# Quantised cross attention: the next queries spread in four parts, and projections rounded without operands from memory

## The chip, the cores and the metric

One core of a Trainium2 chip runs the whole program in one launch. The metric is the device time of one execution in microseconds (us). Five engines work side by side, each through its own list of instructions in order: TensorE (PE, with its weight loads as PEld), VectorE (DVE), ScalarE (ACT), GpSimd (POOL) and SyncE (SP, which issues transfers). They are held together by semaphores only.

## The reference

Inputs are 32 batch items of 56 query tokens with 128 features, and for each item a context of 1500 rows of 128 features. Four layers follow: a linear attention, an ordinary self and cross attention, a full attention, and a quantised layer. The change lies in the cross attention of the last, which is this (16 heads of 8 features, `SCALE` is 1/sqrt(8)):

```python
def _fq(x, delta, zp, n_bits):
    xi = _round_ste(x / delta) + zp
    xq = jnp.clip(xi, 0.0, 2.0 ** n_bits - 1.0)
    return (xq - zp) * delta
...
q, k, v = x @ wq, ctx @ wk, ctx @ wv          # split into heads
sim = einsum('bhid,bhjd->bhij', _fq(q, dq, 128.0, 8), _fq(k, dk, 128.0, 8)) * SCALE
attn = softmax(sim)
out = einsum('bhij,bhjd->bhid', _fq(attn, dw, 0.0, 8), _fq(v, dv, 128.0, 8))
return out @ wo + bo
```

So queries, keys, values and the softmax's weights are all divided by a step, rounded, clipped to 8 bits and used as integers.

## The kernel before

`quantised_cross_attention` handles one batch item after the other. Per item, the 16 heads' 56 queries make 896 columns, cut into seven groups of 128, and the 1500 keys are two halves of 750 or twelve groups of 125. A **step** n (one call of `step` per engine and item, driven by `sweep`) consists of seven **rounds** t = 0 to 6, and works on three items at once:

- Item n is projected. In rounds 0, 1, 2 PE makes 500 columns of keys each (`project`, L1754), in rounds 4, 5, 6 four groups of values each (L1759), all into one PSUM bank `pp`. ACT divides by the step and adds `ROUND` (1.5 x 2^23, which rounds a float32 to an integer): L1836, with a bias and a scale that it reads per partition from memory (`m.round`, `m.rdelta`). PE may write `pp` anew only when ACT has read it. GpSimd clips (L1713) and subtracts `ROUND` into bfloat16: `ki` or `vi` (L1722). The value write of round 5 (k = 4) waits until PE has weighed 8 of the 12 key groups with the older contents of that buffer (L1718).
- Item n-1 is scored. In each round, and for each half h, PE multiplies one group of the spread queries `qb` with the integer keys (`score`, L1770), ACT takes the exponential and sums it up (L1825), GpSimd adds the two halves' sums and multiplies with the weights' step (`total`, L1738). A score needs the exponential of the round before out of the same PSUM half (L1768). DVE inverts the total (L1854) and makes the rounded weights `ph` (L1861). Three rounds later PE transposes them (`turn`, L1783) and DVE copies the result out, clipped, as `pt` (L1847).
- Item n-2 is weighed: PE multiplies the values with the turned weights, key groups 0 to 5 in round 4 and 6 to 11 in round 6 (`weigh`, L1794); DVE masks and sums the heads' blocks (L1889, L1893).

**Spread queries**: the 56 queries of an item, repeated for each of 16 heads and multiplied with a mask that keeps a head's 8 features: 128 x 896 numbers, written by GpSimd into one of two buffers `qb` (L1729). In the kernel before this is one instruction at the head of GpSimd's step n, ahead of the total of round 0 (of item n-1). PE asks for it ahead of the first score of that item (L1766), one step later.

Each engine's order is that of the code: within a round PE does score, turn, score, turn, then the projection, then the weighing; ACT two exponentials, then the rounding; GpSimd the total, then clip and write; DVE copy, invert, copy, weights. The stage ahead, `tokens_l3_cross` (L1601), makes the normalised queries with PE, ACT and DVE; GpSimd has no work in it. The reciprocals `m.rdelta` of the steps have been made long before (L808). All engines meet at a barrier between stages.

Of the kernel before, what the change touches and what calls it, by code (L numbers as in the profile page):

```python
# [5 lines left out]
ALU = mybir.AluOpType  # L6
ACT = mybir.ActivationFunctionType
# [5 lines left out]
B, NQ, NK, D = 32, 56, 1500, 128  # L13
H, DH = 16, 8
# [4 lines left out]
KP, NJ = 125, 12  # L19
HQ = H * NQ  # L20
NT = HQ // 128
# [3 lines left out]
ROUND = 12582912.0  # L25
# [10 lines left out]
def tokens(n):  # L36
    return bass.ds(n * NQ, NQ)
# [1563 lines left out]
def tokens_l3_cross(nc, m, first_c3):  # L1601

    with ExitStack() as ctx:
        sb, ps, sem = memory(nc, ctx, "t4_")
        bank = ps("bank", [128, 8, BANK])
        qr, qc = sb("qr", [128, TOK]), sb("qc", [128, TOK], BF16)
        n5 = Norm(sb, sem, "n5", m.x, m.h, m.eps5, m.ln2g, m.ln2b)
        scaled, o_done, x_ready, q_done, q_rounded, q_clipped, q_out = (
            sem(s) for s in ("scaled", "o_done", "x_ready", "q_done", "q_rounded", "q_clipped", "q_out"))
        with nc.Block() as block:  # L1610
            @block.sync
            def _(sp):
                first_c3.load_turned(sp)

            @block.tensor
            def _(pe):
                for c in range(NCH):
                    pe.wait_ge(scaled, c + 1)
                    pe.matmul(bank[:, 4 + c, 0:CH], m.a1wo[:, :], m.att[:, cols(c)], start=True, stop=True
                              ).then_inc(o_done, 1)  # L1620
                norm_pe(pe, m, n5, bank, x_ready)
                for c in range(NCH):
                    pe.wait_ge(n5.normed, c + 1)
                    pe.matmul(bank[:, c, 0:CH], m.a2wq[:, :], m.h[:, cols(c)], start=True, stop=True
                              ).then_inc(q_done, 1)

            @block.scalar
            def _(act):
                norm_act(act, m, n5, bank)
                for c in range(NCH):  # L1630
                    act.wait_ge(q_done, c + 1)
                    act.activation(qr[:, cols(c)], bank[:, c, 0:CH], ACT.Identity, bias=m.round[:, 0:1],
                                   scale=m.rdelta[:, 4:5]).then_inc(q_rounded, 1)

            @block.vector
            def _(dve):
                for c in range(NCH):
                    dve.tensor_scalar(m.att[:, cols(c)], m.att[:, cols(c)], m.oscale[:, 0:1], None, ALU.mult
                                      ).then_inc(scaled, 1)
                for c in range(NCH):  # L1640
                    dve.wait_ge(o_done, c + 1)
                    dve.scalar_tensor_tensor(out=m.x[:, cols(c)], in0=bank[:, 4 + c, 0:CH], scalar=m.a1bo[:, 0:1],
                                             in1=m.x[:, cols(c)], op0=ALU.add, op1=ALU.add).then_inc(x_ready, 1)
                dve.wait_ge(x_ready, NCH)
                norm_dve(dve, m, n5, bank)
                for c in range(NCH):
                    dve.wait_ge(q_rounded, c + 1)
                    quantise(dve, m.qi[:, cols(c)], qr[:, cols(c)], qc[:, cols(c)], q_clipped, c + 1, q_out)
# [3 lines left out]
def quantised_cross_attention(nc, m, ctx_turned, first_c3):  # L1652
# [4 lines left out]
    with ExitStack() as ctx:  # L1657
# [2 lines left out]
        W = NK + 4  # L1660
        HALF = NK // 2
        PROJECT = (0, 1, 2, 4, 5, 6)
        WEIGH = {4: (0, 6), 6: (6, NJ)}
        TURN_LAG = 3
        E_BUFFERS = 4
# [25 lines left out]
        with nc.Block() as block:  # L1691
            @block.sync
            def _(sp):
                def step(n, p, live):
                    if live(2):
                        sp.wait_ge(proj_done, 6 * (n - 1))
                        sp.dma_start(ct[p][:, :], ctx_turned[bass.ds(n, 1)].rearrange("o d k -> (o d) k")
                                     ).then_inc(ctx_loaded[p], 16)
                sweep(sp, step, 0)

            @block.gpsimd
            def _(pool):
                for t in range(E_BUFFERS):
                    pool.memset(ph[t][:, NK:W], 0.0).then_inc(set_once, 1)

                def clip(n, p, k, live):

                    i = 6 * n + k
                    rows, width = (128, 500) if k < 3 else (KP, 512)
                    if k >= 2 or live(1):  # L1710
                        pool.wait_ge(proj_ready, i - 1)
                    wait_apart(pool, proj_rounded, i + 1, beat)
                    pool.tensor_scalar(clamped[k % 2][0:rows, 0:width], rounded[k % 2][0:rows, 0:width],  # L1713
                                       ROUND + 127.0, ROUND - 128.0, ALU.min, ALU.max).then_inc(proj_clamped, 1)
                    if k < 3 and live(2):
                        pool.wait_ge(s_done, 2 * NT * (n - 1))
                    if k >= 3 and live(2):
                        pool.wait_ge(weighed, NJ * (n - 2) + 4 * (k - 2))  # L1718
                    wait_apart(pool, proj_clamped, i + 1, beat)
                    out = (ki[p][:, 500 * k:500 * k + 500] if k < 3 else  # L1720
                           vi[p][:, 4 * (k - 3):4 * (k - 3) + 4, :].rearrange("p j c -> p (j c)"))
                    pool.tensor_scalar(out, clamped[k % 2][0:rows, 0:width], -ROUND, 1.0, ALU.add, ALU.mult  # L1722
                                       ).then_inc(proj_ready, 1)

                def step(n, p, live):
                    if live(0):
                        if live(2):
                            pool.wait_ge(s_done, 2 * NT * (n - 1))
                        pool.tensor_tensor(qb[p][:, :].rearrange("p (h q) -> p h q", h=H),  # L1729
                                           m.qi[:, tokens(n)].rearrange("p (o q) -> p o q", o=1)  # L1730
                                           .to_broadcast([128, H, NQ]),
                                           m.mask_head[:, :].rearrange("p (h o) -> p h o", o=1)
                                           .to_broadcast([128, H, NQ]), ALU.mult).then_inc(q_spread, 1)
                    for t in range(NT):
                        if live(1):
                            i = NT * (n - 1) + t
                            wait_apart(pool, exped, 2 * i + 2, beat)
                            pool.tensor_scalar(total[:, t:t + 1], half[:, t, 0:1], half[:, t, 1:2], m.delta[:, 7:8],  # L1738
                                               ALU.add, ALU.mult).then_inc(totalled, 1)
                        if live(0) and t in PROJECT:  # L1740
                            clip(n, p, PROJECT.index(t), live)
                sweep(pool, step, 1)

            @block.tensor
            def _(pe):
# [17 lines left out]
                def score(a, p, t, h, first):  # L1763
                    if t == 0 and h == 0:
                        pe.wait_ge(proj_ready, 6 * a + 3)
                        pe.wait_ge(q_spread, a + 1)  # L1766
                    if t or not first:
                        pe.wait_ge(exped, 2 * NT * a + 2 * t + h - 1)  # L1768
                    for k in range(2):
                        last = pe.matmul(sp_[:, 2 * h + k, 0:375], qb[p][:, 128 * t:128 * t + 128],  # L1770
                                         ki[p][:, HALF * h + 375 * k:HALF * h + 375 * k + 375],
                                         start=True, stop=True)
                    last.then_inc(s_done, 1)
# [42 lines left out]
            def _(act):  # L1816
                def step(n, p, live):
                    for t in range(NT):
# [10 lines left out]
                        if live(0) and t in PROJECT:  # L1829
                            k = PROJECT.index(t)  # L1830
                            i = 6 * n + k
                            act.wait_ge(proj_done, i + 1)
                            if k >= 2 or live(1):
                                act.wait_ge(proj_clamped, i - 1)
                            rows, width, d = (128, 500, 5) if k < 3 else (KP, 512, 6)
                            act.activation(rounded[k % 2][0:rows, 0:width], pp[0:rows, 0:width], ACT.Identity,  # L1836
                                           bias=m.round[0:rows, 0:1], scale=m.rdelta[0:rows, d:d + 1]
                                           ).then_inc(proj_rounded, 1)
                sweep(act, step, 1)

            @block.vector
# [361 lines left out]
```

## Time and profile before

| | |
|---|---|
| time, median of 3 runs | 2035.3 us (2030.79 to 2040.44) |
| the profiled execution's own time | 2035.82 us |
| its span, first to last instruction | 2034.1 us |
| mean granted clock of TensorE | 0.924 of full speed |
| PE busy | 1744.9 us (86%) |
| DVE busy | 1398.0 us (69%) |
| ACT busy | 1293.3 us (64%) |
| POOL busy | 985.9 us (48%) |

The changed stage runs from about 1378 us to 1975 us of the span. Times below are in us from the start of the span, durations in us unless marked ns. A row of a timeline is an instruction, or several alike in a row: start, length, engine, line, operation, output <- inputs, shapes, count, and in square brackets how long the engine had been idle and whose result ended that. A busy time can contain a wait for a shared resource. Matmuls are pipelined and overlap, so the distance between two starts tells more than a length.

### The profile page before, as it was taken

What the parts mean: (1) busy time and instruction counts of PE and PEld (TensorE: products, weight loads), DVE (VectorE), ACT (ScalarE), POOL (GpSimd) and SP (SyncE); (2) the same over time, 40 slices, a digit from 0 to 9 for tenths busy, and PEclk for the clock granted to TensorE, in tenths of its full rate; (3) what the DMA queues carried; (4) which work ended last, traced back from release to release, by engine and by line L of the source; (5) the groups of instructions that cost most, each with busy time, mean ns of one, the idle gap of its engine ahead of it and who ended that gap; (6) DMA issues with size and microseconds to landing.
All of it is one profiled execution on the core that took longest, in us unless ns stands there. A gap on an engine that the chain in (4) does not pass through costs nothing. (4 is left out here: it accounts for less than half of the span.)

```text
span 2034.1 us, 58894 instructions
## 1 busy us (share of the span) xinstructions
PE 1744.9 (86%) x21268; PEld 1159.9 (57%) x21268; DVE 1398.0 (69%) x2198; ACT 1293.3 (64%) x2286; POOL 985.9 (48%) x1143
## 2 busy tenths in 40 slices
PE   7986776889999999998788886568999999999988
PEld 6963442556665666666445553334666666666654
DVE  6766866667676666766323336974888888888873
ACT  4433343767777777776433334336999999999963
POOL 4725504445545454543000003516888888888840
PEclk9988886999999999999898887567999999999989
DMA  7620002334444444443227740000111111111100
GB/s 293 225 77 1 0 31 56 82 95 92 100 92 100 96 95 102 91 100 75 100 92 308 307 185 0 0 31 31 47 46 35 40 45 45 45 45 32 43 1 19
DMA packets 48980, 168.00 MB, mean 83 GB/s; under 512 B 14992, under 2 KB 15504, under 8 KB 48912
## 3 DMA queue, kind: packets, MB, share of 16 engines
q1 hardware_dynamic: 48912, 167.09, 27.1%
q8 instruction: 44, 0.72, 0.1%
q14 instruction: 24, 0.20, 0.0%
HBM read 129.25 MB, written 0.92 MB: 64 GB/s over the span
## 5 line engine op out<-in xcount | busy, mean ns | idle before, releaser
L1179 DVE TENSOR_REDUCE c_part<-c_mxp 128x2 f32<-128x1000 f32 x288 | 345.6, 1200 | 146.1 <-PE c_mxp L1055 145.8
L1123 ACT ACTIVATE c_e<-c_stp 125x896 f32<-125x896 f32 x384 | 346.4, 918 | 124.8 <-PE c_stp L1072 119.9
L1825 ACT ACTIVATE c_e<-c_sp,alpha 128x750 f32<-128x750 f32 x448 | 392.2, 892 | 17.4 <-PE c_sp L1770 17.4
L1861 DVE TENSOR_SCALAR c_ph<-c_e,c_inv 128x1500 f16<-128x1500 f32 x224 | 249.1, 1112 | 0.1
L1847 DVE TENSOR_SCALAR c_pt<-c_tp 125x768 bf16<-125x768 f16 x448 | 244.9, 549 | 3.2 <-PE c_tp L1783 1.1
L1783 PE MATMUL c_tp<-ident_h,c_ph 128*128 128x128 f16 x2688 | 224.6, 220 | 21.0 <-DVE c_pt L1847 18.9
L1783 PEld LDWEIGHTS c_tp<-ident_h,c_ph 128*128 128x128 f16 x2688 | 178.2, 98 | 106.7 <-DVE c_pt L1847 60.8
L1770 PE MATMUL c_sp<-c_ki,c_qb 128*128 128x375 bf16 x896 | 218.8, 326 | 10.3 <-ACT c_e L1825 9.8
L979 POOL TENSOR_TENSOR c_qs<-c_topt,pack_ 7x384 f16<-7x384 f16 (+1 forms) x128 | 68.5, 553 | 290.0 <-DVE c_topt L1193 287.5
L1090 PE MATMUL c_pvp<-c_e,c_vx 125*32 125x168 f32 (+1 forms) x6144 | 174.9, 262 | 1.0 <-ACT c_e L1123 1.0
L1836 ACT ACTIVATE c_rounded<-c_pp,round,rdelta 128x500 f32<-128x500 f32 (+1 forms) x192 | 149.1, 776 | 36.1 <-PE c_pp L1759 22.0
L1090 PEld LDWEIGHTS c_pvp<-c_e,c_vx 125*32 125x32 f32 x6144 | 145.8, 110 | 22.9 <-ACT c_e L1123 1.2
L1713 POOL TENSOR_SCALAR c_clamped<-c_rounded 128x500 f32<-128x500 f32 (+1 forms) x192 | 136.2, 709 | 36.8 <-ACT c_rounded L1836 16.6
L1072 PE MATMUL c_stp<-c_qs,c_ks 64*128 64x112 f16 x3072 | 134.6, 210 | 3.3 <-ACT c_e L1123 2.2
L1055 PE MATMUL c_mxp<-c_kh,c_qb 64*128 64x500 f16 x576 | 113.1, 389 | 24.8 <-DVE c_part L1179 13.1
L1072 PEld LDWEIGHTS c_stp<-c_qs,c_ks 64*128 64x128 f16 x3072 | 103.4, 95 | 49.3 <-issue 25.5
L1025 PE MATMUL c_pp<-c_ct,pack_ 128*128 128x500 f32 x192 | 111.7, 665 | 17.2 <-DMA c_ct<-in_ctx_turned 8.2
L1722 POOL TENSOR_SCALAR c_ki<-c_clamped 128x500 bf16<-128x500 f32 x96 | 115.3, 1201 | 17.3 <-issue 15.8
L1038 PE MATMUL c_pp<-pack_,c_ct 128*125 128x128 f32 x768 | 111.2, 289 | 8.1 <-ACT c_kf L1134 0.5
L1770 PEld LDWEIGHTS c_sp<-c_ki,c_qb 128*128 128x128 bf16 x896 | 69.0, 98 | 83.6 <-ACT c_e L1825 46.4
L210 PE MATMUL l_kvp<-l_cn,l_phi 125*128 125x129 f32 x768 | 97.9, 286 | 19.4 <-DVE l_phi L251 19.4
L974 POOL TENSOR_TENSOR c_kl<-c_kf,c_kh 128x500 f16<-128x500 f32 x96 | 109.3, 1139 | 8.0
(246 smaller groups left out, 3272.4 us busy)
## 6 DMA issues: line engine op xcount, KB each, us to landing
c_ct<-in_ctx_turned SPq DMA_DIRECT2D x64, 750.0 KB, 4.2
l_cn<-in_ctx_rows SPq DMA_DIRECT2D x32, 774.0 KB, 4.3
f_cn<-in_ctx_rows SPq DMA_DIRECT2D x32, 774.0 KB, 5.5
c_ks<-c_kh SPq DMA_DIRECT2D x512, 46.9 KB, 2.1
f_ct<-in_ctx_turned SPq DMA_DIRECT2D x32, 750.0 KB, 6.9
c_ks<-c_kl SPq DMA_DIRECT2D x256, 46.9 KB, 2.1
pack_<-in_pack SPq DMA_DIRECT2D x4, 946.0 KB, 8.7
x_<-in_x_turned SPq DMA_DIRECT2D x1, 896.0 KB, 7.5
```

The source lines that it names most:

```text
L1072: last = pe.matmul(stp[:, 2 * (j % 2) + half, 112 * g:112 * g + 112], ks[p][r:r + 64, g, KP * j:KP * j + 128], qs[p][r:r + 64, 112 * g:112 ...
L1090: last = pe.matmul(pvp[q:q + 32, c:c + width], vx[p][:, j, g, :], e[:, j % (2 * GROUP), NQ * h:NQ * h + width], start=(j == 0 and g < 4), ...
L1123: act.activation(e[:, j % (2 * GROUP), :].rearrange("p (a c) -> p a c", a=2), stp[0:KP, 2 * (j % 2):2 * (j % 2) + 2, 0:448], ACT.Exp, scal ...
L1179: dve.reduce_max(part[:, t:t + 5:4, k:k + 1], mxp[:, 0:2, 0:500], axis=AX.X).then_inc(piece_max, 1)
L1713: pool.tensor_scalar(clamped[k % 2][0:rows, 0:width], rounded[k % 2][0:rows, 0:width], ROUND + 127.0, ROUND - 128.0, ALU.min, ALU.max).the ...
L1722: pool.tensor_scalar(out, clamped[k % 2][0:rows, 0:width], -ROUND, 1.0, ALU.add, ALU.mult).then_inc(proj_ready, 1)
L1770: last = pe.matmul(sp_[:, 2 * h + k, 0:375], qb[p][:, 128 * t:128 * t + 128], ki[p][:, HALF * h + 375 * k:HALF * h + 375 * k + 375], start ...
L1783: last = pe.transpose(tp[:, h, 128 * k:128 * k + 128], ph[t % E_BUFFERS][:, KP * j:KP * j + 128], m.ident_h[:, :])
L1825: act.activation(e[t % E_BUFFERS][:, HALF * h:HALF * h + HALF] .rearrange("p (k c) -> p k c", k=2), sp_[:, 2 * h:2 * h + 2, 0:375], ACT.Ex ...
L1836: act.activation(rounded[k % 2][0:rows, 0:width], pp[0:rows, 0:width], ACT.Identity, bias=m.round[0:rows, 0:1], scale=m.rdelta[0:rows, d:d ...
L1847: dve.tensor_scalar(pt[p][:, 6 * h:6 * h + 6, 128 * t:128 * t + 128], tp[0:KP, h, 0:6 * 128].rearrange("p (j c) -> p j c", j=6), HALF_ROUN ...
L1861: dve.tensor_scalar(ph[t % E_BUFFERS][:, 0:NK], e[t % E_BUFFERS][:, :], inv[:, t:t + 1], HALF_ROUND, ALU.mult, ALU.add).then_inc(p_ready, 1)
```

## The change

Three edits, all for the quantised cross attention:

1. The spread of item n is no longer one instruction at the head of GpSimd's step. It is cut by heads into four instructions of 4 heads (224 columns) each, which stand in rounds 2, 3, 5 and 6 of the same step, behind that round's total and ahead of that round's clip. PE's first score waits for all four.
2. ACT's rounding uses `Copy` with an immediate bias, without scale: no operand per partition.
3. So that the division by the step is still done, the weights `m.a2wk` and `m.a2wv` are multiplied once with the reciprocal step, by GpSimd, in the stage ahead.

```diff
@@ tokens_l3_cross
+            @block.gpsimd
+            def _(pool):
+                for weight, d in ((m.a2wk, 5), (m.a2wv, 6)):
+                    pool.tensor_scalar(weight[:, :], weight[:, :], m.rdelta[:, d:d + 1], None, ALU.mult
+                                       ).then_inc(per_step, 1)
@@ quantised_cross_attention
+        SPREAD = (2, 3, 5, 6)
@@ gpsimd
                 def step(n, p, live):
-                    if live(0):
-                        if live(2):
-                            pool.wait_ge(s_done, 2 * NT * (n - 1))
-                        pool.tensor_tensor(qb[p][:, :].rearrange("p (h q) -> p h q", h=H),
-                                           m.qi[:, tokens(n)].rearrange("p (o q) -> p o q", o=1)
-                                           .to_broadcast([128, H, NQ]),
-                                           m.mask_head[:, :].rearrange("p (h o) -> p h o", o=1)
-                                           .to_broadcast([128, H, NQ]), ALU.mult).then_inc(q_spread, 1)
                     for t in range(NT):
                         if live(1):
                             i = NT * (n - 1) + t
                             wait_apart(pool, exped, 2 * i + 2, beat)
                             pool.tensor_scalar(total[:, t:t + 1], half[:, t, 0:1], half[:, t, 1:2], m.delta[:, 7:8],
                                                ALU.add, ALU.mult).then_inc(totalled, 1)
+                        if live(0) and t in SPREAD:
+                            if t == SPREAD[0] and live(2):
+                                pool.wait_ge(s_done, 2 * NT * (n - 1))
+                            h = H // len(SPREAD) * SPREAD.index(t)
+                            some = slice(h, h + H // len(SPREAD))
+                            pool.tensor_tensor(qb[p][:, :].rearrange("p (h q) -> p h q", h=H)[:, some, :],
+                                               m.qi[:, tokens(n)].rearrange("p (o q) -> p o q", o=1)
+                                               .to_broadcast([128, H // len(SPREAD), NQ]),
+                                               m.mask_head[:, some].rearrange("p (h o) -> p h o", o=1)
+                                               .to_broadcast([128, H // len(SPREAD), NQ]), ALU.mult
+                                               ).then_inc(q_spread, 1)
                         if live(0) and t in PROJECT:
                             clip(n, p, PROJECT.index(t), live)
@@ tensor, score
-                        pe.wait_ge(q_spread, a + 1)
+                        pe.wait_ge(q_spread, len(SPREAD) * (a + 1))
@@ scalar
-                            rows, width, d = (128, 500, 5) if k < 3 else (KP, 512, 6)
-                            act.activation(rounded[k % 2][0:rows, 0:width], pp[0:rows, 0:width], ACT.Identity,
-                                           bias=m.round[0:rows, 0:1], scale=m.rdelta[0:rows, d:d + 1]
-                                           ).then_inc(proj_rounded, 1)
+                            rows, width = (128, 500) if k < 3 else (KP, 512)
+                            act.activation(rounded[k % 2][0:rows, 0:width], pp[0:rows, 0:width], ACT.Copy,
+                                           bias=ROUND).then_inc(proj_rounded, 1)
```

## Rows read from the trace of the kernel before

**Rows 1.** Busy us (instructions) by stretch; last columns: granted clock, DMA share, GB/s.

```profile
1640.00:1740.00 100.00, 95.62 (x1086) 67.34 (x1086) 87.80 (x169) 92.37 (x189) 83.10 (x112) 1.00 0.14 46
...
1100.00:1150.00 50.00, 42.63 (x373) 27.19 (x371) 16.69 (x50) 19.77 (x55) 0.00 (x0) 0.90 0.80 311
```

**Rows 2.** Timeline of GpSimd, end of one step: start, length, instruction, idle before.

```profile
1664.54 0.62 POOL L1722 TENSOR_SCALAR c_vi<-c_clamped 125x512 bf16<-125x512 f32 x1 [1.04 <-PE c_op L1794]
1665.14 0.34 POOL L1738 TENSOR_SCALAR c_total<-c_half,pack_ 128x1 f32<-128x1 f32 x1
1665.56 0.61 POOL L1713 TENSOR_SCALAR c_clamped<-c_rounded 125x512 f32<-125x512 f32 x1
...
1666.94 1.69 POOL L1729 TENSOR_TENSOR c_qb<-qi,pack_ 128x896 bf16<-128x896 f32 x1
```

**Rows 3.** The line of the spread: durations ns min/median/max, first and last start.

```profile
L1729 POOL TENSOR_TENSOR c_qb<-qi,pack_ x32: 1683/2026/2369, 1378.7 to 1936.5; 128x896 bf16<-128x896 f32 x28, 128x896 bf16<-128x896 bf16 x4
```

**Rows 4.** Waits, 1450 to 1936: who waited, total us, times, longest.

```profile
DVE c_inv L1854 <- POOL c_total L1738: 48.5, 94, 1.4
...
POOL c_vi L1722 <- PE c_op L1794: 27.9, 27, 1.0
```

**Rows 5.** Timeline of TensorE, one step from its first score.

```profile
1663.93 0.76 PE L1794 MATMUL c_op<-c_pt,c_vi 125*32 125x224 bf16 x24
1664.69 0.49 PE L1770 MATMUL c_sp<-c_ki,c_qb 128*128 128x375 bf16 x2
...
1666.01 1.06 PE L1754 MATMUL c_pp<-c_ct,pack_ 128*128 128x500 f32 x2
1666.91 0.48 PE L1770 MATMUL c_sp<-c_ki,c_qb 128*128 128x375 bf16 x2
...
1673.73 0.49 PE L1770 MATMUL c_sp<-c_ki,c_qb 128*128 128x375 bf16 x2 [0.36 <-ACT c_e L1825]
...
1674.60 0.49 PE L1770 MATMUL c_sp<-c_ki,c_qb 128*128 128x375 bf16 x2
1675.25 0.51 PE L1783 MATMUL c_tp<-ident_h,c_ph 128*128 128x128 f16 x6 [0.16 <-DVE c_pt L1847]
1675.60 1.09 PE L1759 MATMUL c_pp<-pack_,c_ct 128*125 128x128 f32 x8
1676.62 0.76 PE L1794 MATMUL c_op<-c_pt,c_vi 125*32 125x224 bf16 x24
1677.31 0.49 PE L1770 MATMUL c_sp<-c_ki,c_qb 128*128 128x375 bf16 x2
...
1679.56 0.48 PE L1770 MATMUL c_sp<-c_ki,c_qb 128*128 128x375 bf16 x2
...
1681.89 0.76 PE L1794 MATMUL c_op<-c_pt,c_vi 125*32 125x224 bf16 x24
```

**Rows 6.** GpSimd by shape, whole span: count, busy us, mean ns, idle before.

```profile
L655 POOL TENSOR_TENSOR s_kb<-ki_,pack_ 128x896 bf16<-128x896 f32 x24 | 40.0, 1686 | 35.0 <-DVE s_pr L783 35.0
L959 POOL TENSOR_TENSOR c_qs<-qst,pack_ 128x448 f16<-128x448 f32 x28 | 26.5, 948 | 7.4 <-POOL c_qs L979 3.7 <-PE c_stp L1072 3.6
```

**Rows 7.** ScalarE by shape, whole span, same columns.

```profile
L1836 ACT ACTIVATE c_rounded<-c_pp,round,rdelta 125x512 f32<-125x512 f32 x96 | 74.8, 779 | 24.3 <-PE c_pp L1759 22.0
...
L1464 ACT ACTIVATE f_pt<-f_tp 125x512 f32<-125x512 f32 x48 | 26.9, 595 | 92.6 <-PE f_tp L1399 92.6
```

**Rows 8.** Timeline of ScalarE in the same step.

```profile
1667.19 0.77 ACT L1836 ACTIVATE c_rounded<-c_pp,round,rdelta 128x500 f32<-128x500 f32 x1
1667.85 0.88 ACT L1825 ACTIVATE c_e<-c_sp,alpha 128x750 f32<-128x750 f32 x1
...
1668.71 0.88 ACT L1825 ACTIVATE c_e<-c_sp,alpha 128x750 f32<-128x750 f32 x1
...
1672.71 0.88 ACT L1825 ACTIVATE c_e<-c_sp,alpha 128x750 f32<-128x750 f32 x1
```

**Rows 9.** Timeline of VectorE, round 0 of that step.

```profile
1665.28 0.55 DVE L1893 TENSOR_REDUCE att<-c_masked 128x224 f32 x1
```

More of the change, by code:

```diff
@@ L1607, in tokens_l3_cross @@
         n5 = Norm(sb, sem, "n5", m.x, m.h, m.eps5, m.ln2g, m.ln2b)
-        scaled, o_done, x_ready, q_done, q_rounded, q_clipped, q_out = (
-            sem(s) for s in ("scaled", "o_done", "x_ready", "q_done", "q_rounded", "q_clipped", "q_out"))
+        scaled, o_done, x_ready, q_done, q_rounded, q_clipped, q_out, per_step = (
+            sem(s) for s in ("scaled", "o_done", "x_ready", "q_done", "q_rounded", "q_clipped", "q_out", "per_step"))
         with nc.Block() as block:
```

## The prediction

> **What bounds the kernel now.** I read four views of the changed stage, the quantised cross attention, in this order. The table by stretches [rows 1] says that no engine has much room there: in 100 us of it TensorE (PE) is busy 95.6, ScalarE (ACT) 92.4, VectorE (DVE) 87.8 and GpSimd (POOL) 83.1 us, at a granted clock of 1.00, the upper level (2.4 GHz). So the step (one batch item, seven rounds t = 0 to 6) is a ring of engines that wait for each other, and a shorter instruction is worth only what the ring lets through. Between the spread at 1666.94 [rows 2] and the last at 1936.5 [rows 3] lie 15 steps: 269.6 / 15 = **17.97 us a step**.
>
> The GpSimd timeline [rows 2] shows the cost that the change is aimed at. The query spread (`c_qb`, L1729) runs between two steps, for 1.69 to 2.37 us [rows 3], and the row total of round 0 comes behind it. DVE's reciprocal needs that total, DVE's in-order copies stand behind the reciprocal, and PE's transposes need the copies: the waits [rows 4] have 48.5 us of DVE for the total in some 27 steps, and the PE timeline [rows 5] a transpose at 1675.25 that could have started at 1674.60 + 0.33 = 1674.93, so 0.32 us late.
>
> The same two views show what I take for decisive. In round 5 GpSimd writes a quarter of the values (`c_vi`, L1722) and waits 1.04 us for PE to have weighed eight of the twelve key groups; it does so in 27 of 27 steps [rows 4]. PE weighs those in round 6, its last work before the next step's first score: the weighing starts at 1663.93 [rows 5], `c_vi` at 1664.54 [rows 2], 0.61 later. So GpSimd's round 6 always begins after PE has all but finished the step. Today nobody on PE waits for what follows; the spread was done a whole step earlier.
>
> **The change part by part.**
> *Scaling two weights once* (two GpSimd multiplies of 128x128 in the stage ahead, where that engine has no work): I count nothing. The cover is that stage, about 20 us of PE, ACT and DVE work in chains; without it the price would be two operations that by the rows for larger tiles [rows 6] take under 1 us each.
>
> *Rounding without operands.* L1836 takes 779 ns for 125x512; L1464, a copy of the same shape out of PSUM with no operand from memory, takes 595 [rows 7]: 0.18 us less, six times a step, 1.1 us of ACT. Its pitch (start to next start) is 0.66 (1667.19 to 1667.85 [rows 8]), so I take 0.66 - 0.19 = 0.47 for the new one. What this brings on PE needs the walk below.
>
> *The spread in four parts.* GpSimd products of this kind take 948 ns for 448 columns and 1686 for 896 [rows 6]: 738 / 448 = 1.65 ns a column on 0.21 us fixed. A part of 224 costs 0.21 + 0.37 = **0.58 us**, four cost 2.32, 0.63 more than one whole. Bounds of a part: a quarter of 1.69, 0.42, if nothing is fixed; and 0.58 + (2.37 - 1.69) = 1.26 if it meets what lengthened half the spreads of before. I take 0.58, as at the place of the last part DVE runs a reduction (1665.28 [rows 9]) and then waits for PE. The Trainium skill ("SBUF — State Buffer", Who interferes with whom) says that VectorE's two-port operations and GpSimd shut each other out for a whole instruction, whoever starts first, and that reductions never do so here; by that rule too the last part runs free and costs 0.58, and the sum stays 2050; parts one and two could each lose a long VectorE operation, off the path.
>
> *The wait that is added to the end of the step.* The fourth part stands in round 6, behind that round's total, hence behind the `c_vi` that waits for PE's weighing. The next item's first score now wants all four parts. PE is in order: behind that score stand all its scores, transposes and projections. From the start of the weighing: 0.61 to `c_vi`, 0.60 for it (1664.54 to 1665.14), 0.42 for the total (to 1665.56) [rows 2], 0.58 for the part and 0.05 to wake PE (an estimate between nothing and the 0.08 between a total's end and the next start): **2.26 us**, where today the score follows after 0.76 (1663.93 to 1664.69 [rows 5]). PE so stands still for 1.50 us in each of 30 steps (items 2 to 31, those with both a next item and a weighing). Part three, in round 5, is put ahead of the 1.04 us wait and costs 0.58: hidden by it. The parts in rounds 2 and 3 delay the totals of round 3 and 4, which the removed spread delayed more.
>
> *What PE gets back.* Call X the time from first score to the weighing of round 6; today 1664.69 to 1681.89 = 17.20 [rows 5]. PE's own pitches: a round without projection 1.32 (1664.69 to 1666.01), a key projection 0.90 (to 1666.91), a value projection ahead of a weighing 1.02, a weighing 0.69, round 5 whole 2.25 (1677.31 to 1679.56). Without any wait X = 3 x 2.22 + 1.32 + (1.32 + 1.02 + 0.69) + 2.25 + 1.32 + 1.02 = 15.60. One wait for ACT remains: round 3 has no projection, so PE reaches round 4 early. The third projection starts at 2 x 2.22 + 1.32 = 5.76, its rounding 1.18 later (1666.01 to 1667.19) at 6.94; ACT by itself gets there at 2.50 + 2 x (0.47 + 2 x 0.86) = 6.88. Exponentials of round 3 at 7.41 and 8.27 (pitch 0.86); the score of round 4 comes 1.02 behind the former (1672.71 [rows 8] to 1673.73 [rows 5]): 8.43 and 9.29, not 7.98. Then 0.66, 1.02, 0.69, 2.25, 1.32, 1.02: X = **16.25**. The same walk with 0.66 for the rounding is bound by ACT (7.26 instead of 6.94, then 7.92) and gives 16.76; today's 17.20 is that plus 0.44, of which 0.32 is the late transpose above. So the walk agrees with the trace of before, and the change wins back 0.44 by punctual totals and 0.51 by the rounding.
>
> **The sum.** A step takes 16.25 + 2.26 = 18.51 us against 17.97: +0.54, times 30 = +16.2 us. In the first item's projections, where projection and rounding alternate, six roundings save 6 x 0.18 = 1.1 us. Net +15.1 us on the profiled execution of 2035.8 us (span 2034.1 and 1.7 around it), which lies 0.5 above the median of 2035.3: **2050 us**. Ends of the unknowns: a part at 0.42 makes 0.16 x 30 = 5 less (2045); at 1.26, 20 more (2071); X at 16.76, if the rounding brings nothing, 15 more (2066).
>
> **The rivals.** 0.5% is 10 us, about what a measurement of this kernel tells from no change.
> (1) *Paid back in full, no change.* ACT's lead from PE's pause could let PE run without any wait: X = 15.60, a step of 17.86, 30 x -0.11 - 1.1 = -4 us: 2031. For it: ACT ends with spare time in the pause. Against: the wait in round 4 hangs on PE's own third projection, not on ACT's lead. Cases between this and the forecast fill 2031 to 2045.
> (2) *Faster, as the description suggests.* If the fourth part were done by the time PE wants it, a step would be 16.25 + 0.76 = 17.01, 30 x -0.96 - 1.1 = -30 us: 2005. For it: 48.5 us of DVE's waits go. It turns on GpSimd passing the round-5 write 1.5 us sooner, and the 27 waits there [rows 4] speak against it.
> (3) *Slower by far.* The last part is shut out by DVE (+0.68 a step, 2071), or late totals persist (X = 17.20 less the rounding's 0.51: 16.69, +0.44 a step, 2064), or PE's pauses cost it its clock: in 1100 to 1150, with PE busy 42.6 of 50 us, the clock granted was 0.90 [rows 1], and a tenth of 15.6 us of PE work a step is +47 us (2097). For it: all three have been seen in this trace. Against: the reduction at that place, and shorter GpSimd pieces.
>
> **How the numbers follow.** The forecast has 0.58; rival 1 with what lies between 0.20; rival 2 0.05; rival 3 0.17. Of the forecast's 0.58 a tenth lies under 2045. Faster by over 0.5% (under 2025): 0.05. Within 0.5%: 0.20 + 0.06 = 0.26. Slower: 0.69. The range, 2036 to 2070, leaves out rival 2, the lower half of rival 1 and the clock case.
>
> **What would show it.** Right: a new PE wait for `c_qb` (L1729's new line) of about 1.5 us ahead of the first score of 30 steps; the wait of DVE for the total of round 0 mostly gone; roundings of 0.59; spread parts of 0.58; a step of 18.5 us; `c_vi` of round 5 still released by PE. Wrong, if PE's first score finds the parts there (rival 2), if X falls under 16 (rival 1), if the parts read 1.2 us or the granted clock falls (rival 3). The step I trust least is X: it adds pitches of one step.

## The result and the profile after

The kernel after takes 2058.84 us (median of 8 runs, 2049.87 to 2067.13), the kernel before beside it on the same chip 2036.37 us (8 runs). The ratio is 1.0103, with a 95% interval of 1.0083 to 1.0122: **slower by 1.0%**, 22.5 us, where 15 were forecast. The profiled execution of after took 2061.5 us, with a span of 2059.7 and a mean granted clock of 0.920 (before: 2034.1 and 0.924).

Of the 25.6 us between the two spans 21.1 lie in the changed stage: from PE's first projection to DVE's last reduction it lasts 1975.1 - 1378.85 = 596.3 us before and 2000.8 - 1383.44 = 617.4 after. The other 4.5 are there already when the stage ahead starts, in code that the change doesn't touch; the executions of one kernel differ by more than that (2049.87 to 2067.13).

The page of after, its busy times and two of its groups (idle before the group and its releaser at the end of the line):

```profile
PE 1739.5 (84%) x21268; PEld 1175.1 (57%) x21268; DVE 1414.9 (69%) x2198; ACT 1258.1 (61%) x2286; POOL 980.8 (48%) x1241
...
L1780 PE MATMUL c_sp<-c_ki,c_qb 128*128 128x375 bf16 x896 | 219.3, 327 | 63.4 <-POOL c_qb L1744 43.8
...
L1846 ACT ACTIVATE c_rounded<-c_pp 128x500 f32<-128x500 f32 (+1 forms) x192 | 114.8, 598 | 24.8 <-PE c_pp L1764 9.3
```

ACT is busy for 35 us less than before, as the shorter rounding intends, and POOL for 5 less, and yet the program is longer. The second line is why: PE's scores now wait 43.8 us for the spread queries `c_qb`, a wait that the kernel before doesn't have. The waits of the steady stretch (1450 to 1960), which answer to [rows 4], with total, times and longest:

```profile
PE c_sp L1780 <- POOL c_qb L1744: 43.8, 28, 1.6
...
DVE c_inv L1863 <- POOL c_total L1737: 14.8, 54, 0.4
POOL c_vi L1729 <- PE c_op L1804: 14.7, 28, 0.6
```

DVE's wait for the totals falls from 48.5 us (51.0 in this longer window) to 14.8, and what remains is 0.3 us at a time. GpSimd's wait for the weighing remains, 0.5 us each instead of 1.0. The new wait is PE's, once per step and 1.6 us long. GpSimd's timeline at the end of a step, as in [rows 2]:

```profile
1677.24 0.55 POOL L1744 TENSOR_TENSOR c_qb<-qi,pack_ 128x224 bf16<-128x224 f32 x1
1677.88 0.61 POOL L1720 TENSOR_SCALAR c_clamped<-c_rounded 125x512 f32<-125x512 f32 x1
1679.01 0.74 POOL L1729 TENSOR_SCALAR c_vi<-c_clamped 125x512 bf16<-125x512 f32 x1 [0.52 <-PE c_op L1804]
1679.75 0.34 POOL L1737 TENSOR_SCALAR c_total<-c_half,pack_ 128x1 f32<-128x1 f32 x1
1680.05 0.55 POOL L1744 TENSOR_TENSOR c_qb<-qi,pack_ 128x224 bf16<-128x224 f32 x1
```

And PE's, as in [rows 5], from one first score to the next:

```profile
1662.15 0.49 PE L1780 MATMUL c_sp<-c_ki,c_qb 128*128 128x375 bf16 x2 [1.57 <-POOL c_qb L1744]
...
1670.58 0.50 PE L1780 MATMUL c_sp<-c_ki,c_qb 128*128 128x375 bf16 x2 [0.32 <-ACT c_e L1835]
...
1678.40 0.76 PE L1804 MATMUL c_op<-c_pt,c_vi 125*32 125x224 bf16 x24
1680.73 0.49 PE L1780 MATMUL c_sp<-c_ki,c_qb 128*128 128x375 bf16 x2 [1.57 <-POOL c_qb L1744]
```

A step is 1680.73 - 1662.15 = 18.58 us (before 17.97). PE's walk from first score to the weighing of round 6 is 1678.40 - 1662.15 = 16.25 (before 17.20); the tail from there to the next first score is 2.33, of which PE stands still for 1.57.

### The profile page after: what moved, and what is told of

Its sections match the earlier page's. It is cut to its first block and busy times, and to the rows that moved or that the text cites. A ratio compares the mean times of both kernels' runs of the same rounds, so it can differ in the third digit from the quotient of the medians.

```text
span 2059.7 us, 58992 instructions
## 1 busy us (share of the span) xinstructions
PE 1739.5 (84%) x21268; PEld 1175.1 (57%) x21268; DVE 1414.9 (69%) x2198; ACT 1258.1 (61%) x2286; POOL 980.8 (48%) x1241
## 5 line engine op out<-in xcount | busy, mean ns | idle before, releaser
L1835 ACT ACTIVATE c_e<-c_sp,alpha 128x750 f32<-128x750 f32 x448 | 393.2, 901 | 84.4 <-PE c_sp L1780 84.4
L1780 PE MATMUL c_sp<-c_ki,c_qb 128*128 128x375 bf16 x896 | 219.3, 327 | 63.4 <-POOL c_qb L1744 43.8
L1870 DVE TENSOR_SCALAR c_ph<-c_e,c_inv 128x1500 f16<-128x1500 f32 x224 | 257.7, 1151 | 0.1
L1793 PEld LDWEIGHTS c_tp<-ident_h,c_ph 128*128 128x128 f16 x2688 | 188.5, 98 | 59.5 <-issue 3.5
L1737 POOL TENSOR_SCALAR c_total<-c_half,pack_ 128x1 f32<-128x1 f32 x224 | 139.1, 621 | 60.8 <-ACT c_e L1835 57.1
L1846 ACT ACTIVATE c_rounded<-c_pp 128x500 f32<-128x500 f32 (+1 forms) x192 | 114.8, 598 | 24.8 <-PE c_pp L1764 9.3
L1720 POOL TENSOR_SCALAR c_clamped<-c_rounded 128x500 f32<-128x500 f32 (+1 forms) x192 | 118.3, 616 | 23.4 <-ACT c_rounded L1846 4.2
```

The costliest lines, as they stand in the source:

```text
L1793: last = pe.transpose(tp[:, h, 128 * k:128 * k + 128], ph[t % E_BUFFERS][:, KP * j:KP * j + 128], m.ident_h[:, :])
L1835: act.activation(e[t % E_BUFFERS][:, HALF * h:HALF * h + HALF] .rearrange("p (k c) -> p k c", k=2), sp_[:, 2 * h:2 * h + 2, 0:375], ACT.Ex ...
L1870: dve.tensor_scalar(ph[t % E_BUFFERS][:, 0:NK], e[t % E_BUFFERS][:, :], inv[:, t:t + 1], HALF_ROUND, ALU.mult, ALU.add).then_inc(p_ready, 1)
```

## The experiments

All edit the kernel after, except e2, which edits the kernel before. Theory A is that of the prediction: the last part closes the step because it stands behind a value write that waits for PE's weighing. The rivals are named with each run. Ratios are to the kernel before, with a 95% interval; steps and pauses (PE's idle time ahead of an item's first score) are read in the steady stretch, around 1650 us. The edits are shown shortened.

### Each half of the change alone: e2 and e3

e2 is the kernel before with the new rounding and the scaled weights:

```diff
-act.activation(rounded, pp, ACT.Identity, bias=m.round, scale=m.rdelta)
+act.activation(rounded, pp, ACT.Copy, bias=ROUND)
+pool.tensor_scalar(weight, weight, m.rdelta, None, ALU.mult)   # stage ahead
```

> The kernel before with the new rounding alone (the spread stays one instruction at the head of the step). Theory A: X falls by the 0.51 us that the rounding's shorter pitch gives where PE waits for ACT, the late totals stay: a step of 17.45, 30 x -0.52 - 1 = -17 us, 2019 us. Rival C (the late totals are what holds the ring, and the rounding is hidden): GpSimd's own round of 2.39 us (total, clip, write) does not get shorter, so 2030 to 2036 us.

2034.70 us, ratio 0.9979 (0.9950 to 1.0008). The step is still about 18.0 us: A's 2019 failed, and C's 2030 to 2036 came. The wait that holds it there is the one of [rows 4], now longer than before (window 1450 to 1950, where the kernel before has 51.0 us in 98 times):

```profile
DVE c_inv L1859 <- POOL c_total L1744: 68.7, 110, 1.4
```

So the shorter rounding alone can't be told from no change: ACT is sooner done, and DVE waits longer for the total behind the undivided spread.

e3 is the kernel after with the old rounding:

> The changed kernel with the rounding of before (bias and scale from memory, no multiplied weights): the split alone. Theory A: X = 16.76 by the walk, plus the tail of 2.33 that the trace after shows: a step of 19.09, 30 x 1.12 = +34 us, 2070 us. Rival C (the rounding brings nothing): as the changed kernel, 2059 us.

2073.18 us, ratio 1.0166 (1.0109 to 1.0223); the step is 18.99 us, as A had it (19.09 and 2070 us). Against the 18.58 of after, the rounding is worth 0.41 us a step where the spread is split. PE's waits show where: ahead of the score of round 4 it waits 0.70 us for ACT, and 0.32 in the kernel after. From first score to the weighing of round 6 e3 takes 16.79 us, where the prediction's walk with the old rounding gives 16.76; in after it is 16.25. So the old rounding costs 0.54 us there, of which a shorter tail to the next first score (2.20 instead of 2.33) gives 0.13 back.

### Moving the last part: e1, e5 and e6

e1 takes the last part out of round 6; e5 and e6 write the same columns in one and in two pieces.

```diff
-SPREAD = (2, 3, 5, 6)
+SPREAD = (1, 2, 3, 5)    # e1
+SPREAD = (3,)            # e5
+SPREAD = (3, 5)          # e6
```

> The changed kernel with the four parts in rounds 1, 2, 3 and 5 instead of 2, 3, 5 and 6, so that the last part stands ahead of the value write that waits for PE, not behind it. Theory A (the place of the last part makes the loss): PE's pause ahead of the first score goes, a step is 16.25 + 0.76 = 17.0 to 17.2 us, some 25 us under the kernel before: 2007 to 2014 us. Rival B (four parts cost GpSimd more work and more collisions with VectorE, wherever they stand): the work is the same, so the time stays near the changed kernel, 2050 to 2060 us, and PE's pauses only move to another line.

2029.09 us, ratio 0.9958 (0.9922 to 0.9994); the step is 17.66. PE no longer waits for `c_qb`, so the place of the last part is what costs the time, and B's 2050 to 2060 falls; but the 2007 to 2014 that A gave don't come either. GpSimd's timeline says why:

```profile
1667.56 1.45 POOL L1729 TENSOR_SCALAR c_vi<-c_clamped 125x512 bf16<-125x512 f32 x1 [0.18 <-issue]
1669.00 0.34 POOL L1737 TENSOR_SCALAR c_total<-c_half,pack_ 128x1 f32<-128x1 f32 x1
1669.30 0.56 POOL L1744 TENSOR_TENSOR c_qb<-qi,pack_ 128x224 bf16<-128x224 f32 x1
1669.94 0.61 POOL L1720 TENSOR_SCALAR c_clamped<-c_rounded 125x512 f32<-125x512 f32 x1
1670.73 1.09 POOL L1729 TENSOR_SCALAR c_vi<-c_clamped 125x512 bf16<-125x512 f32 x1 [0.18 <-POOL c_clamped L1720]
1671.81 0.34 POOL L1737 TENSOR_SCALAR c_total<-c_half,pack_ 128x1 f32<-128x1 f32 x1
1672.22 0.61 POOL L1720 TENSOR_SCALAR c_clamped<-c_rounded 125x512 f32<-125x512 f32 x1
1673.02 0.62 POOL L1729 TENSOR_SCALAR c_vi<-c_clamped 125x512 bf16<-125x512 f32 x1 [0.18 <-issue]
```

It waits for no other engine; 0.18 us at a time is the hand-over between a clip and its write. GpSimd itself has become the bound. The same value write takes 0.62, 1.09 or 1.45 us by where it falls.

> The changed kernel with the spread in one piece of 896 columns behind the total of round 3, which has no clip; rounding as changed. With the parts in rounds 1, 2, 3 and 5 GpSimd was never idle and a step took 17.66 us. Theory A2 (there GpSimd's own work sets the step): one piece of 1.69 instead of four of 0.55 with their gaps saves about 0.6 us of it, a step of 17.0 to 17.2, 2010 to 2018 us beside 2036 before. Rival E (a late total costs more than GpSimd's sum: the total of round 4 stands 1.7 us behind the spread and DVE's copies behind it): a step of 17.6 or more, 2026 us or more.

2012.88 us, ratio 0.9883 (0.9848 to 0.9917); steps of 17.3 to 17.4.

> The changed kernel with two parts of 448 columns behind the totals of rounds 3 and 5. Theory A2 (GpSimd's sum): two parts of 0.95 save about 0.4 us against four, a step of 17.2 to 17.4, 2016 to 2024 us. Rival E (late totals): better than the one piece, as each total waits for 0.95 at most: below its time. Rival B (the number of parts doesn't matter): 2028 us, as with the parts in rounds 1, 2, 3 and 5.

2012.99 us, ratio 0.9890 (0.9860 to 0.9921); steps of 17.29 and 17.39. **Both beat the two kernels**, by 1.1% against before. GpSimd hardly waits for another engine here either. Rival E of both runs (late totals decide) falls, as one piece and two take the same time. Where GpSimd is the bound, pieces would cost their fixed part: by shape the spread takes 0.554 us for 224 columns, 0.932 for 448 and 1.684 for 896, so 2.22, 1.86 or 1.68 us a step. From e1 to e6 that is 0.36 us less (2.22 - 1.86), and the step falls by 0.32 (17.66 to the mean of 17.29 and 17.39); the last 0.18, from e6 to e5, isn't seen in the time. The sizes fit from e1 to e6, but these runs change the places together with the number of pieces, so the fixed part isn't shown by itself.

### The rounding where the spread no longer closes the step: e11

e6 with the old rounding, as in e3.

> Two parts in rounds 3 and 5 with the rounding of before (bias and scale from memory). With the new rounding this arrangement took 2013 us and GpSimd had hardly a wait. Theory A with the walk (PE waits for ACT once the totals are punctual): X = 16.76, a step of 17.5 against 17.3, +6 to +8 us, about 2020 us. Rival C (GpSimd's sum sets the step, the rounding is hidden): 2013 us within 3. Rival G (the rounding is worth its full 0.41 us a step, as between the changed kernel and the split alone): 2025 us.

2023.40 us, ratio 0.9923 (0.9894 to 0.9951); steps of 17.60 and 17.50, with PE waiting 0.7 us for ACT once a step, as A's walk has it (17.5). C's 2013 falls; the time alone can't tell A's 2020 from G's 2025. The rounding is worth about 10 us here (2023.40 - 2012.99), and in the kernel before the step doesn't get shorter by it (18.0 in e2, 17.97 before). The two halves of the change depend on each other: what the shorter rounding gives is passed on only if the undivided spread no longer holds up the totals at the head of the step.

### What holds the last part: e4, e7, e8 and e12

e4 takes PE's weighing away from ahead of the value write of round 5, by weighing the eight key groups already in round 4:

```diff
-WEIGH = {4: (0, 6), 6: (6, NJ)}
+WEIGH = {4: (0, 8), 6: (8, NJ)}
```

> The changed kernel with key groups 0 to 7 weighed in round 4 and 8 to 11 in round 6 (0 to 5 and 6 to 11 before), so that the value write of round 5 no longer waits for PE's round 6. Parts and places stay. Theory A: the last part then waits only for the total of round 6, so for ACT: about 17.6 us from the first score, a step of 17.6, 30 x -0.37 - 1 = -12 us against before: 2024 us; PE's pause is 0.5 us instead of 1.57. Rival B (the parts' work and collisions): near the changed kernel, 2055 us. Rival D (it is any part behind the total of round 6 that costs, not the value write): PE's pause stays 1.3 us or more.

2059.97 us, ratio 1.0104 (1.0040 to 1.0168): as slow as after, where A expected 2024. The write waits for PE no more, and PE's pause is the same, above D's 1.3. GpSimd's timeline in e4, and PE's first score behind it:

```profile
1655.05 0.69 POOL L1737 TENSOR_SCALAR c_total<-c_half,pack_ 128x1 f32<-128x1 f32 x1 [0.31 <-ACT c_e L1835]
1655.70 0.56 POOL L1744 TENSOR_TENSOR c_qb<-qi,pack_ 128x224 bf16<-128x224 f32 x1
1656.34 0.61 POOL L1720 TENSOR_SCALAR c_clamped<-c_rounded 125x512 f32<-125x512 f32 x1
1657.14 1.09 POOL L1729 TENSOR_SCALAR c_vi<-c_clamped 125x512 bf16<-125x512 f32 x1 [0.18 <-issue]
1658.22 0.34 POOL L1737 TENSOR_SCALAR c_total<-c_half,pack_ 128x1 f32<-128x1 f32 x1
1658.52 0.56 POOL L1744 TENSOR_TENSOR c_qb<-qi,pack_ 128x224 bf16<-128x224 f32 x1
```

```profile
1659.20 0.49 PE L1780 MATMUL c_sp<-c_ki,c_qb 128*128 128x375 bf16 x2 [1.59 <-POOL c_qb L1744]
```

The last wait of GpSimd is now for ACT's exponential of round 5. From there on its queue is unbroken: a total, part three, a clip, a write (1.09 instead of 0.74), the total of round 6, part four. Part three, which the prediction counted as hidden by the wait, is in this chain, and the longer write takes the rest.

e7 adds to e4 that part three goes from round 5 to round 1, e8 does that to after:

```diff
-SPREAD = (2, 3, 5, 6)
+SPREAD = (1, 2, 3, 6)
```

> Parts in rounds 1, 2, 3 and 6, and eight key groups weighed in round 4, so that neither PE nor a part in round 5 holds GpSimd ahead of the last part. Theory A2 (with eight groups weighed early GpSimd's own chain from the total of round 5 on set the pause of 1.59 us): without the part in round 5 the pause falls by its 0.64, to 0.9 to 1.0 us. Rival D (whatever stands in round 6 waits for ACT's last exponential): the pause stays 1.5 us or more.

One execution: 2054.88 us, a pause of 1.54, a step of 18.56. A's 0.9 to 1.0 missed, and the rival's figure came, but not by its reason. GpSimd's timeline in e7, from the last wait to part four:

```profile
1643.64 0.65 POOL L1737 TENSOR_SCALAR c_total<-c_half,pack_ 128x1 f32<-128x1 f32 x1 [0.35 <-PE c_sp L1780]
1644.25 0.56 POOL L1744 TENSOR_TENSOR c_qb<-qi,pack_ 128x224 bf16<-128x224 f32 x1
...
1656.48 0.56 POOL L1744 TENSOR_TENSOR c_qb<-qi,pack_ 128x224 bf16<-128x224 f32 x1
```

From the total of round 1 on GpSimd waits for no other engine for 13 us. Its entry into the chain has moved to the head of the step, and a part that is moved within the step stays in the chain.

> Parts in rounds 1, 2, 3 and 6, weighing as before (six and six). Here the value write of round 5 waits for PE's round 6. Theory A: that wait grows by the part that is no longer ahead of it (0.52 to 1.1 us) and PE's pause stays 1.5 to 1.6 us, the time 2055 to 2060 us. Rival (GpSimd's own chain alone sets the pause, the wait for PE is only its shadow): the pause falls to 0.9 to 1.0 us, the time to 2040 us.

One execution: 2065.39 us, a pause of 1.58, as after; the value write waits 0.62 us for PE and not the 1.1 expected, since GpSimd, whose writes grew to 1.45 us, is late by itself.

e12 goes further than e4: it also leaves out the parts of rounds 2, 3 and 5 in the steady stretch.

```diff
 # on top of e4, from item 4 on
-if live(0) and t in SPREAD:
+if live(0) and t == 6:
```

> Eight of the twelve key groups are weighed in round 4, so that the value write of round 5 waits for no weighing, and from item 4 on GpSimd writes only the last of the four parts, in round 6: the parts of rounds 2, 3 and 5 are left out (PE scores those heads with older queries, at the same cost in instructions). The edit of the weighing alone left PE's pause at 1.59 us and the step at 18.61. S (a second loop, PE's first score, ACT's exponentials, the total of round 0, all of GpSimd's rounds, the last part, sets the pause there): the loop loses 3 x 0.55 = 1.66 us, more than the pause, so PE waits for c_qb under 0.3 us, the step is 18.61 - 1.59 = 17.0, up to 17.4 if GpSimd's own work bounds it as with two parts in rounds 3 and 5, and the time 2059 - 28 x 1.2 to 1.6 = 2014 to 2026. P (it is the place of the part by itself, behind the total of round 6 and whatever PE does last, that sets the pause): the pause stays above 1.3 us, the step above 18.3, the time 2050 to 2060.

2043.57 us, ratio 1.0036 (1.0018 to 1.0053); step 18.20, pause 1.19. Neither figure was right. The work that was left out was in the chain (S: the pause falls by 0.40), but not by its whole 1.66 us, as a third entry comes next. GpSimd's timeline in e12:

```profile
1649.55 0.62 POOL L1729 TENSOR_SCALAR c_vi<-c_clamped 125x512 bf16<-125x512 f32 x1 [0.18 <-POOL c_clamped L1720]
1650.46 0.70 POOL L1737 TENSOR_SCALAR c_total<-c_half,pack_ 128x1 f32<-128x1 f32 x1 [0.30 <-ACT c_e L1836]
1651.13 0.55 POOL L1745 TENSOR_TENSOR c_qb<-qi,pack_ 128x224 bf16<-128x224 f32 x1
```

and ACT's, the last two exponentials of the item:

```profile
1648.42 0.88 ACT L1836 ACTIVATE c_e<-c_sp,alpha 128x750 f32<-128x750 f32 x1
1649.18 0.20 ACT L1836 ACTIVATION_READ_ACCUMULATOR c_e<-c_sp,alpha 128x1 f32 x1
1649.28 0.89 ACT L1836 ACTIVATE c_e<-c_sp,alpha 128x750 f32<-128x750 f32 x1
1650.05 0.21 ACT L1836 ACTIVATION_READ_ACCUMULATOR c_e<-c_sp,alpha 128x1 f32 x1
```

Now nothing of GpSimd's own holds the part, and still PE waits 1.19 us: the part stands behind the total of round 6, the total behind the item's last exponential (ends 1650.26), and that behind the item's last score. PE has nothing but a projection and four weighings left behind that score. So this place alone, behind the total of round 6, makes PE stand still for 1.19 us a step, a little under P's 1.3; the value write's wait, or GpSimd's other rounds, each lift that to about 1.6.

### A part more: e9 and e10

An extra part of the same size goes into a buffer that nobody reads, directly ahead of the last part (e9) or of the first (e10):

```diff
+if t == 6:     # e10: t == 2
+    pool.tensor_tensor(spare, queries, mask, ALU.mult)   # 128 x 224
```

> The changed kernel with one more part, a copy of the last one into an unused buffer, directly ahead of the last part in round 6 (nothing is left out). Theory A (the tail behind PE's weighing sets the step): 0.55 more in each of 30 steps, on the path: +16 us against the changed kernel, about 2075 us, PE's pause 2.1 us. Rival (the pause is filled by something else, and GpSimd has room): under +5 us.

2115.59 us, ratio 1.0385 (1.0348 to 1.0422): 57 us above after, where 16 were expected. The pause is 1.97 us, but the step is 20.57, 2.0 longer. The stretches of e9 (busy time and count of PE, PE loads, DVE, ACT and POOL, then granted clock, DMA share, GB/s) show where the rest is:

```profile
1480.00:1900.00 420.00, 372.86 (x3933) 266.97 (x3935) 333.57 (x618) 324.42 (x702) 320.77 (x493) 0.93 0.11 37
...
1677.00:1681.00 4.00, 4.00 (x20) 2.22 (x20) 2.10 (x4) 2.06 (x5) 2.22 (x3) 0.59 0.21 89
1681.00:1697.00 16.00, 14.22 (x171) 10.62 (x169) 13.89 (x26) 13.71 (x30) 12.62 (x21) 1.00 0.07 10
```

After this pause the granted clock falls for some 4 us, to 0.59 over that stretch, partly at the lower level (1.2 GHz). In the kernel after, the 420 us of the first row have 1.00:

```profile
1480.00:1900.00 420.00, 377.25 (x4300) 276.71 (x4299) 369.80 (x681) 353.67 (x773) 338.51 (x521) 1.00 0.12 40
```

Two key projections of e9 by PE's timeline, the first behind the pause, the second 3.4 us later:

```profile
1678.69 1.98 PE L1771 MATMUL c_pp<-c_ct,pack_ 128*128 128x500 f32 x2
...
1682.10 1.06 PE L1771 MATMUL c_pp<-c_ct,pack_ 128*128 128x500 f32 x2
```

So it goes in 25 of 28 steps, counted from one weighing of round 6 to the next, from item 2 on; from first score to weighing these take 17.8 to 17.9 us. In the other three the clock stays at 1.00 behind a pause of 2.10 or 2.11, A's 2.1. There that stretch takes 16.26 us, as in the kernel after, and the step 19.12: 0.54 longer, which is A's part of 0.55. In the profiled executions the 28 steps take 573.3 us, and 522.1 in after. Of the 51.2 us between them 28 x 0.54 = 15 are the part, as A had it, and the other 36 come with the lower clock.

> The same extra part, but in round 2, directly ahead of the first part. Theory A (only the tail behind PE's weighing counts): it is paid out of the 0.52 us that GpSimd waits in round 5, so 0 to +4 us against the changed kernel, 2059 to 2063 us, the wait in round 5 gone, the pause near 1.6 us. Theory F (a second loop of the same length runs from PE's first score over ACT and all of GpSimd's rounds back to the last part, which is why weighing earlier brought nothing): at least +10 us, 2069 us or more.

2116.75 us, ratio 1.0382 (1.0346 to 1.0417). The pause is 2.35 us, and here too steps of two kinds follow each other. Two of PE's pauses, each with the first key projection behind it:

```profile
1521.27 0.49 PE L1787 MATMUL c_sp<-c_ki,c_qb 128*128 128x375 bf16 x2 [2.35 <-POOL c_qb L1751]
...
1522.59 1.06 PE L1771 MATMUL c_pp<-c_ct,pack_ 128*128 128x500 f32 x2
...
1540.63 0.49 PE L1787 MATMUL c_sp<-c_ki,c_qb 128*128 128x375 bf16 x2 [2.35 <-POOL c_qb L1751]
...
1542.76 1.91 PE L1771 MATMUL c_pp<-c_ct,pack_ 128*128 128x500 f32 x2
```

From first score to the weighing of round 6 the first takes 16.25 us at a clock of 1.00, the second 17.92 at 0.90. Where the clock is 1.00, a step takes 19.36 us, 0.78 above that of after: the 0.55 of the part, and writes that fell worse. In such a step GpSimd waits 0.35 us for ACT ahead of the total of round 1 (1587.62), and from there to the last part (1601.27) for no other engine. So A's 0 to +4 us fails without the clock, a part far from the end of the step costs no less than one at its end, and F, that GpSimd's other rounds are in the chain, holds: 28 x 0.78 = 22 us. The 28 steps take 48.1 us more than in after; the other 26 come with the lower clock, in 18 of them.

## Why the prediction was right, and where it was not

**Direction and mechanism held.** PE's new wait for `c_qb` ahead of each first score, 1.57 us (forecast 1.50), comes 28 times in the window's 510 us, once per step. e1 takes it away by the place of the parts alone, e5 and e6 with fewer pieces.

**X held**: 16.25 us. Of its two gains, the punctual totals show in DVE's wait (48.5 to 14.8 us) and the rounding in e3 (0.54 of X against the forecast 0.51; 0.41 of the step). They don't simply add up: without the punctual totals, in e2, the rounding brings nothing. The wait at round 4 that the walk foresaw is the `[0.32 <-ACT c_e L1835]` in PE's rows above, and the score behind it starts 8.43 us after the first one, as the walk says. Rival 1, X = 15.60, so fell.

**The rates held.** Roundings took 598 ns (595 foreseen), parts 0.554 us (0.58), in 128 instructions between 552 and 560 ns. So the last part ran free, as the sentence from the Trainium skill ("SBUF — State Buffer", Who interferes with whom) had it for a reduction beside it; the loss that it allowed parts one and two did not come, as no part of the 128 exceeded 560 ns. Scaling the weights cost nothing: the stage ahead takes 22.45 us from its first matmul to the first projection, and took 22.55; the two multiplies lie in it with GpSimd idle for 20.85 us behind them:

```profile
1360.50 1.83 POOL L1618 TENSOR_SCALAR pack_<-pack_,rdelta 128x128 f32<-128x128 f32 x2 [15.89 <-POOLq L96]
1383.18 0.20 POOL L1711 MEMSET c_ph<- 128x4 f16 x4 [20.85 <-POOLq L96]
```

**The tail was mis-sized, by a little, and partly by luck.** In the rows above its terms are 0.61 + 0.74 + 0.30 + 0.55 + 0.13 = 2.33 us, where the forecast had 0.61 + 0.60 + 0.42 + 0.58 + 0.05 = 2.26. The value write ("0.60 for it") took 0.14 more. DVE now makes a group of weights beside it (1.23 us from 1678.06), which is the likely reason; no run varied that. Waking PE took 0.08 more, the total 0.12 less and the part 0.03 less, so misses of 0.22 and 0.15 all but cancel. A step is 18.58 instead of 18.51, 0.07 more.

**A term was missing: the first steps.** By PE's weighings of round 6, the stages of before and after are level up to item 2 (1430.42 - 1378.85 = 51.57 us, 1435.05 - 1383.44 = 51.61). The next step takes 17.75 us before and 20.53 after, 2.8 us instead of the forecast 0.54. PE's timeline of after in that step:

```profile
1437.76 0.58 PE L1780 MATMUL c_sp<-c_ki,c_qb 128*128 128x375 bf16 x2 [1.95 <-POOL c_vi L1729]
...
1440.04 1.75 PE L1764 MATMUL c_pp<-c_ct,pack_ 128*128 128x500 f32 x2
...
1442.93 1.06 PE L1764 MATMUL c_pp<-c_ct,pack_ 128*128 128x500 f32 x2
```

A longer pause, and behind it a projection at a lower clock (1.75 us against 1.06, with 0.57 granted in the 4 us from 1437.76), as in e9. So the clock case of rival 3 came in one step of after, not in all. The 28 steps behind it are 0.60 us longer each, 16.8 in all, and the end of the stage, where the last item has the pause but no projections beside it, 1.5. 2.8 + 16.8 + 1.5 = 21.1 us is the whole difference of the stage. The -1.1 us of the first projections came by half: first projection to first score went from 16.42 to 15.87 us, and the pauses of the first items took that back, as the level stages at item 2 show.

**The reason for the pause was right but not the only one**, and here a step of the argument failed. "It turns on GpSimd passing the round-5 write 1.5 us sooner", it said of rival 2, and "hidden by it" of part three. e4 lets GpSimd pass the write without that wait, and the pause remains; e12 takes away the earlier parts too, and 1.19 us remain. Whatever comes last on GpSimd, the weighing (after), the exponential of round 5 (e4), GpSimd's own rounds (e7) or the exponential of round 6 (e12), the last part stands behind it, and PE's next first score behind that. The prediction found one of these entries, the one that comes last in after, and took it for the cause. The cause is that a part which PE needs at once is made at the end of the same step. Rival 2's 2005 us needs that part to be elsewhere, and the best seen that way is 2013.

## What to carry to other kernels

When work is cut up and moved into another engine's slack, ask first who wants its last piece and when: a consumer a full step later hides it, one at the head of the next step turns the producer's whole queue into part of the loop. Removing the wait that the trace names is then worth only the distance to the next entry into the same loop, so add up the chain from each instruction that can hold the producer up. Two big pieces ahead of a slack can beat four small ones at its end: here parts in rounds 3 and 5 gave 2013 us, against 2036 before, 2059 with the four, and 2029 with four placed early.

## What was not expected of the hardware

Half a microsecond of GpSimd's work a step cost 57 us, the greater part of it because PE's granted clock fell behind most of the longer pauses. With 1.57 us of pause in each step after keeps 1.00 in 1480 to 1900; with 1.97 (e9) and 2.35 (e10) the stretch has 0.93 and 0.94, and the first key projection behind a pause takes up to 1.98 us where 1.06 would do. The length of a pause doesn't settle it alone: e10's two pauses of 2.35 us shown above stand ahead of clocks of 1.00 and 0.90, and a pause of 1.95 in after (1437.76) is followed by 0.57 over 4 us, one of 1.99 in e12 (1451.62) by 1.00. What settles it stays open here.

GpSimd's writes of the same shape, such as `c_vi`, took between 0.61 and 1.45 us by where they fell. With GpSimd off the end of the loop that is what bounds the kernel: in e1 it waits for nobody, and 1.45 and 1.09 us stand in its timeline where 0.62 would do. That VectorE's operations beside them lengthen them is likely by their places, but no run here varied it by itself.
